# Two-layer cross attention on one core: TensorE's work grouped by tile shape, with projections at three places of a unit

## The chip, the cores and the metric

The kernel runs on one core of a Trainium2 chip. Its time is device microseconds, the median of several executions. Engines are named as in the profile: PE is TensorE (PEld its weight loads), DVE is VectorE, ACT is ScalarE, POOL is GpSimd, and SP is SyncE, which here issues nearly all DMAs. They wait for each other by semaphores.

## The reference

Two cross-attention layers run one behind the other over 8 batches of 56 query rows against a context of 1500 rows, hidden size 512, 32 heads of 16.

```python
# layer 0: K and V are projections of the context
Q = (x @ Wq.T + bq); K = (ctx @ Wk.T + bk); V = (ctx @ Wv.T + bv)      # split in 32 heads of 16
attn = softmax(where(mask0, Q K.T / 4, -inf)) V
x = layernorm(x + attn @ Wo.T + bo) * ln_g + ln_b
# layer 1: K and V are the context itself
z = layernorm(x) * gamma + beta
Q = z @ Wq1.T
out = x + softmax(where(mask1, Q ctx.T / 4, -inf)) ctx @ Wout.T
```

## The kernel before

**Units.** The work is cut into 64 units, named (layer, ct, b): a layer, one of four tiles of 128 channels (8 heads), and a batch. The table `PLAN` lists the units in order with, for each of the six groups (`G = 6`) of a unit, a list of tokens. All engines walk the same table, each doing its part of each token, so the table alone sets every engine's order. A turn of 8 units (`turn_of(b)`) handles layer 0 of batch b + 1 and layer 1 of batch b interleaved and is repeated six times. `first_units` and `last_units` write out the ends, here the first stretch and the tail.

**One unit on TensorE** (`unit`, `behind`). Each group scores 250 of the 1500 context rows against 8 heads x 56 queries: `score` issues 16 matmuls, 8 on array rows 0 to 63 and 8 on rows 64 to 127 (4 heads in each half, shape 64 x 125 with 224 columns). Values are split into a high and a low part, so a score is the sum of three products; the fourth, `max_rows` by `max_keys`, subtracts each row's maximum and adds the mask. In a unit's first group this fourth product is a pass of its own ("max"), since the maxima come last. ScalarE then takes the exponential of each of the group's two tiles into a ring of four (`probs`). `weigh(u, g)` multiplies a group's exponentials with the values, as 16 instructions of 32 columns of the array each (125 x 32). `total` ("sum") adds the exponentials up with ones in the same 32-column shape, 32 instructions; most of the additions were made before by GpSimd (`add_up`).

**Rounds** ("R"). Maxima are found a unit ahead: `max_round(u + 1, r)` computes raw products for 500 context rows with 2 matmuls of 500 columns on the two 64-row halves. VectorE takes the row maximum of each half (`take_max`, two instructions for each). A unit has six rounds. Round r + 1 waits for VectorE at each half (`s_red`), since each half has a single PSUM bank. After six rounds VectorE reduces to `max_cols`, TensorE transposes it (`turn`, 112 x 128, line 707), and VectorE copies it to `max_rows` (`set_rows`).

**Jobs.** Other TensorE work shares two PSUM banks (`job_ps`) in the order of the table (`Banks`): K(n, b) and V(j, b), the key and value projections of the next batch (12 matmuls of 500 or 512 columns on the full array each, some 2.7 us), "sum", the transpose, "out" (output projection), "z" and "Q1" (to layer 1). ScalarE empties V and the high part of K, VectorE the low part of K (`key_lo_part`).

**Elsewhere.** "split" cuts a piece of the next context into high (ScalarE) and low (VectorE, line 966). "spread" has GpSimd write the next unit's queries block by block (`blk_hi`, `blk_lo`). `divide` on VectorE is four instructions behind the sum. "centre", "scale", "normalise" are the layer norms on VectorE, with GpSimd's power in between.

The waits that tie a group to those before it are these, in `score` and in ScalarE's loop (n counts score tiles, two a group; `SC` is 3, the number of score banks; `RING` is 4).

```python
if passes[0] == 0 and n + RG > SC:
    pe.wait_ge(s_exp, n + RG - SC)          # score: a free bank
...
act.wait_ge(s_score, n + 1)
if n >= RING:
    act.wait_ge(s_pv, u * G + g - 1)        # exponential: group g - 2 has been weighted
```

Of the kernel before, what the change touches and what calls it, by code (L numbers as in the profile page):

```python
# [18 lines left out]
F32 = mybir.dt.float32  # L19
# [17 lines left out]
RG = 2  # L37
# [38 lines left out]

LN = ("centre", "scale", "normalise")
OPEN = ["spread", "R", "max", "sum"]
# [3 lines left out]
def group(*tokens):  # L82
    return ["weigh"] + list(tokens)


def plain(open_=OPEN, **at):

    return [list(open_)] + [group(*at.get(f"g{g}", ("R",))) for g in range(1, G)]


def first_units():

    return [((0, 0, 0), plain(("spread", K(4, 0), "R"), g1=(K(5, 0), "R"), g5=("R", K(6, 0)))),
            ((0, 1, 0), plain(g1=("R", K(7, 0)), g3=("R", K(8, 0)))),
            ((0, 2, 0), plain(("spread", "max", K(9, 0), "sum", "R"), g1=(K(10, 0), "R"), g3=("R", K(11, 0)), g4=("R", "split", "split", "q0"),
                              g5=("R", "split", "split"))),
            ((0, 3, 0), plain(("spread", "max", "sum", "split", "split", K(0, 1)), g1=("split", "split", "R", V(0, 1)),
                              g2=("split", "split", "R", K(1, 1), V(1, 1)), g3=("split", "split", "R", V(2, 1)), g4=("R", K(2, 1)), g5=("R", V(3, 1), "R"))),
            ((0, 0, 1), [["max", "sum", V(4, 1)], group(V(5, 1), ("out", 0, 0), *LN), group(V(6, 1), V(7, 1), "z"),
                         group("Q1", "spread", V(8, 1), "R", V(9, 1), "R"), group("R", V(10, 1), "R"), group("R", K(3, 1), "R", V(11, 1))])]  # L100
# [15 lines left out]


def last_units(b):

    c = b + 1  # L120
    rest = [((0, 3, c), plain(g5=("R", ("out", 1, b - 1)))),
            ((1, 2, b), plain(g2=("R", ("out", 0, c)), g3=(LN[0], "R", LN[1]), g4=("R", LN[2]), g5=("z", "R", "Q1"))),
            ((1, 3, b), plain()),
            ((1, 0, c), plain(g5=("R", ("out", 1, b)))), ((1, 1, c), plain()), ((1, 2, c), plain()),
            ((1, 3, c), [["max", "sum"]] + [group()] * (G - 1))]
    head = turn_of(b)[:4]
    head[3] = ((0, 2, c), plain(g3=(K(11, c), "R")))
    return head + rest
# [82 lines left out]
def cross_attention(nc, x, xT, ctx, ctxT, mask0, mask1, mask0T, mask1T,  # L211
# [4 lines left out]
    with stack:  # L216
# [423 lines left out]
        def _(pe):  # L640
# [222 lines left out]
            for u in range(NU):  # L863
                unit(u)
# [400 lines left out]
```

## Time and profile before

| | us |
|---|---|
| median of 3 runs | 1543.79 (1543.25 to 1544.99) |
| profiled execution, its own time | 1546.18 |
| its span in the trace | 1544.4 |
| TensorE busy | 1486.3 (96%) |
| VectorE busy | 908.1 (59%) |
| GpSimd busy | 680.4 (44%) |
| ScalarE busy | 585.4 (38%) |

TensorE counts as busy while a matmul of it is in flight, and matmuls overlap: steps are best read from start to start. The mean granted clock of TensorE over the span is 0.976 of full speed.

### The profile page before, as it was taken

The page shows a single profiled execution, that of the slowest core. Times are in us where ns is not written, and L with a number is a line of the kernel's source. Part 1 is how long each engine was busy: PE and PEld are TensorE (multiplying, and loading weights), DVE is VectorE, ACT ScalarE, POOL GpSimd, SP SyncE. Part 2 cuts the span into 40 slices and gives each one's busy share as a digit, 9 for nine tenths or more (in the row PEclk, how much of TensorE's full clock was granted, in tenths as well). Part 3 has the DMA queues.
Part 4 walks back from the last instruction along what each step waited for, and adds up shares of the span by engine and source line. Part 5 has one row for each costly group of instructions (what it writes and reads, how often), then busy time and mean ns, then how long its engine had stood idle before and what let it go on. Part 6 is the DMA issues. An engine that isn't in the chain of part 4 may idle for free.

```text
span 1544.4 us, 42586 instructions
## 1 busy us (share of the span) xinstructions
PE 1486.3 (96%) x18048; PEld 1148.9 (74%) x18048; DVE 908.1 (59%) x2292; ACT 585.4 (38%) x1194; POOL 680.4 (44%) x662
## 2 busy tenths in 40 slices
PE   5998999999999999999999999999999999999897
PEld 3776777877787777777777777777777877787775
DVE  4255535677356763568536783568636686366663
ACT  3233313443244433444334442344334443343233
POOL 0234223563346532465335552456325563356464
PEclk9999889999999999999999999999999999999798
DMA  9644431335413552145702556134711456012220
GB/s 338 235 149 164 170 113 70 115 127 196 169 62 115 193 210 101 61 145 181 268 27 90 172 196 222 52 115 141 240 54 61 145 166 228 1 62 83 93 79 25
DMA packets 117289, 209.66 MB, mean 136 GB/s; under 512 B 9724, under 2 KB 90492, under 8 KB 116508
## 3 DMA queue, kind: packets, MB, share of 16 engines
q1 hardware_dynamic: 116988, 206.60, 39.2%
q8 instruction: 143, 2.34, 0.7%
q14 instruction: 46, 0.38, 0.1%
q10 hardware_dynamic: 112, 0.34, 0.1%
HBM read 153.96 MB, written 76.57 MB: 149 GB/s over the span
## 4 chain that ended last, share of the span: by engine, by line
PE 90%; DVE 5%; DMA 3%; issue 1%; ACT 1%; POOL 0%; POOLq 0%; SPq 0%; ACTq 0%; DVEq 0%
PE sc_ps L741 23%; PE job_ps L664 18%; PE job_ps L677 18%; PE pv_ps L762 12%; PE max_ps L701 11%; PE job_ps L777 4%; PE job_ps L807 2%; PE job_ps L789 2%; DVE max_ps L979 2%; DVE xt_lo L966 1%; DMA wk_lo<-weights 1%; DMA weights<-in_Wk0T_dram 1%; DMA weights<-in_Wv0T_dram 1%; PE job_ps L707 0%; DVE norm L1087 0%
## 5 line engine op out<-in xcount | busy, mean ns | idle before, releaser
L979 DVE CUSTOM_DVE_ANT_0 max_ps<-max_ps,bias_row 112x500 f32<-112x500 f32 x768 | 506.9, 701 | 346.6 <-PE max_ps L701 345.8
L935 ACT ACTIVATE probs<-sc_ps 125x448 f32<-125x448 f32 x768 | 380.5, 542 | 414.5 <-PE sc_ps L741 378.1
L1199 POOL TENSOR_TENSOR acc<-acc,probs 125x448 f32<-125x448 f32 x384 | 442.7, 1178 | 124.1 <-ACT probs L935 124.1
L1199 POOL TENSOR_TENSOR acc<-probs 125x448 f32<-125x448 f32 x128 | 147.3, 1171 | 369.8 <-ACT probs L935 369.8
L741 PE MATMUL sc_ps<-max_rows,max_keys 64*125 64x224 f32 x1536 | 230.3, 272 | 2.0 <-DVE max_rows L991 1.5
L762 PE MATMUL pv_ps<-probs,vals 125*32 125x112 f32 x6144 | 230.1, 267 | 1.7 <-issue 1.1
L741 PEld LDWEIGHTS sc_ps<-max_rows,max_keys 64*125 64x125 f32 x1536 | 175.8, 188 | 6.4 <-issue 2.2
L677 PE MATMUL job_ps<-wv_hi,xt_hi 128*125 128x512 f32 x384 | 162.9, 424 | 8.7 <-ACT vals L890 5.5
L762 PEld LDWEIGHTS pv_ps<-probs,vals 125*32 125x32 f32 x6144 | 135.9, 110 | 46.7 <-issue 2.9
L664 PE MATMUL job_ps<-xt_hi,wk_hi 128*128 128x500 f32 x384 | 158.9, 414 | 4.2 <-DVE xt_lo L966 4.2
L875 ACT ACTIVATE key_hi<-job_ps,cols 128x500 fp32r<-128x500 f32 x96 | 65.1, 678 | 247.1 <-PE job_ps L664 189.8
L890 ACT ACTIVATE vals<-job_ps 125x512 f32<-125x512 f32 x96 | 57.1, 597 | 253.8 <-PE job_ps L677 253.8
L677 PE MATMUL job_ps<-wv_lo,xt_hi 128*125 128x512 f32 x384 | 153.2, 399 | 0.0
L677 PE MATMUL job_ps<-wv_hi,xt_lo 128*125 128x512 f32 x384 | 153.2, 399 | 0.0
L664 PE MATMUL job_ps<-xt_lo,wk_hi 128*128 128x500 f32 x384 | 150.1, 391 | 0.0
L664 PE MATMUL job_ps<-xt_hi,wk_lo 128*128 128x500 f32 x384 | 149.8, 390 | 0.0
L1175 POOL TENSOR_TENSOR blk_hi<-q_hi,hmask 128x224 fp32r<-128x224 f32 x64 | 37.5, 586 | 249.0 <-PE sc_ps L741 214.0
L741 PE MATMUL sc_ps<-blk_hi,key_hi 64*125 64x224 f32 x768 | 130.2, 294 | 1.7 <-issue 1.7
L741 PE MATMUL sc_ps<-blk_hi,key_lo 64*125 64x224 f32 x792 | 124.7, 273 | 0.0
L741 PE MATMUL sc_ps<-blk_lo,key_hi 64*125 64x224 f32 x768 | 120.0, 271 | 0.0
L741 PE MATMUL sc_ps<-blk_hi,mem_hi 64*125 64x224 f32 x672 | 112.0, 289 | 0.0
L979 DVE DVE_READ_ACCUMULATOR2_ANT chunk_max<- 112x1 f32 x768 | 108.4, 141 | 0.0
(92 smaller groups left out, 2372.3 us busy)
## 6 DMA issues: line engine op xcount, KB each, us to landing
vals<-in_ctx_dram SPq DMA_DIRECT2D x32, 750.0 KB
context_turned<-in_ctxT_dram SPq DMA_DIRECT2D x7, 3000.0 KB, 17.2
mem_hi<-context_hi SPq DMA_DIRECT2D x28, 750.0 KB, 6.7
xt_lo<-context_turned SPq DMA_DIRECT2D x21, 1000.0 KB, 5.2
context_hi<-xt_hi SPq DMA_DIRECT2D x21, 1000.0 KB, 4.2
context_lo<-xt_lo SPq DMA_DIRECT2D x21, 1000.0 KB, 7.7
mem_lo<-context_lo SPq DMA_DIRECT2D x27, 750.0 KB, 4.5
wo<-in_Wo0T_dram SPq DMA_DIRECT2D x8, 1024.0 KB, 8.1
```

The lines of the kernel that those rows point to most:

```text
L664: mm = pe.matmul(bank[:, 0:CW], x, y, start=k == 0 and m == 0, stop=k == KT - 1 and m == 2)
L677: mm = pe.matmul(bank[0:TP, :], x, y, start=k == 0 and m == 0, stop=k == KT - 1 and m == 2)
L701: pe.matmul(max_ps[h][0:PW, 0:CW], q2, keys[rows_of(h), c * CW:(c + 1) * CW], start=True, stop=True).then_inc(s_max, 1)
L741: mm = pe.matmul(sc_ps[(n + h) % SC][0:TP, jj * WH:(jj + 1) * WH], x[rows_of(h), :], y[rows_of(h), :], start=m == 0 and (jj == 0 or len(pa ...
L762: mm = pe.matmul(pv_ps[CG * p:CG * p + CG, 0:PW], vals[0:TP, v0, :], tile_of(n + h)[:, jj, q * PW:(q + 1) * PW], start=j == 0, stop=j == J ...
L777: mm = pe.matmul(bank[CG * p:CG * p + CG, 0:PW], vals[0:TP, ONES, :], x[h][:, jj, q * PW:(q + 1) * PW], start=n == 0 and jj == 0, stop=n = ...
L875: nc.scalar.activation(key_hi[:, ct % 2, c * CW:(c + 1) * CW], job_ps[banks.slot(key)][:, 0:CW], ACT.Identity, bias=cols[:, 1, ct:ct + 1]) ...
L890: nc.scalar.activation(e_flat[0:TP, j * H:(j + 1) * H], job_ps[banks.slot(key)][0:TP, :], ACT.Copy).then_inc(s_free_act, 1)
L935: nc.scalar.activation(tile_of(n).rearrange("p j c -> p (j c)"), sc_ps[n % SC][0:TP, 0:W], ACT.Exp).then_inc(s_exp, 1)
L979: nc.vector.tensor_tensor_reduce(out=bank, in0=bank, in1=bias_row[:, layer, c * CW:(c + 1) * CW], scale=1.0, scalar=FLOOR, op0=ALU.add, op ...
L1175: nc.gpsimd.tensor_tensor(blk_hi[:, par(u), :, :], q_hi[layer][:, ct, :].bitcast(F32).unsqueeze(1).to_broadcast(shape), m, ALU.mult).then_ ...
L1199: nc.gpsimd.tensor_tensor(acc[0:TP, h, :], first, probs[0:TP, n % RING * W:(n % RING + 1) * W], ALU.add).then_inc(s_acc, 1)
```

## The change

The table is written anew. The opening list of a unit holds two rounds, the maxima's pass directly before weighting, and the sum directly behind it; "divide", VectorE's part of the sum, becomes a token of its own. Projections stand only in groups 1, 3 and 5 (`one`, `two`, `three`), right behind the scores. A group that holds some does no weighting, and the next weighting takes all groups that are due. A round stands right ahead of the next scores. The last group has no round. "add" is VectorE's part of an output projection as a token of its own.

```diff
-OPEN = ["spread", "R", "max", "sum"]
+OPEN = ["spread", "R", "max", "weigh", "sum", "R", "divide"]
...
-def group(*tokens):
-    return ["weigh"] + list(tokens)
...
-def plain(open_=OPEN, **at):
+def plain(one=(), two=(), three=(), **at):
...
+    groups = [list(OPEN)]
+    for g in range(1, G):
+        stint = {1: one, 3: two, 5: three}.get(g, ())
+        groups.append((list(stint) or ["weigh"]) + ["R"] * (g < G - 1) + list(at.get(f"g{g}", ())))
+    return groups
...
-            ((0, 1, c), plain(g2=(K(7, c), "R"), g5=("R", K(8, c)))),
...
-            ((0, 2, c), plain(g5=("R", K(11, c)))),
...
+            ((0, 1, c), plain((K(7, c),), (), (K(8, c),))),
...
+            ((0, 2, c), plain((), (K(11, c),), (), g4=("split",), g5=("split",))),
...
-                behind_job(("Q1", c))
-                load_wo(Wo1T)
                 behind_scores(AT[1, 3, b])
                 load_mem_lo(0, c)
                 load_mem_hi(1, c)
+                behind_job(("Q1", c))
+                load_wo(Wo1T)
...
                     elif x == "weigh":
-                        weigh(u, g - 1)
+                        for n in range(weighed, u * G + g):
+                            weigh(*divmod(n, G))
+                        weighed = u * G + g
...
                     if g == 0 and u:
                         score(u, g, (0, 1, 2))
-                        weigh(u - 1, G - 1)
...
-                        if x == "R" or x in ("sum", "z", "Q1") or isinstance(x, tuple):
+                        if x in ("R", "divide", "z", "Q1") or isinstance(x, tuple) and x[0] != "out":
...
-                        if x == "sum":
+                        if x == "divide":
                             divide(u - 1, step)
```

In a turn, the units (1, 0, b), (0, 1, c) and (1, 1, b) now have one projection in group 1 (the first of them not for b = 0) and one in group 5; (0, 2, c), (1, 2, b) and (0, 3, c) have nothing in group 1 and something in group 3; (1, 3, b) and (0, 0, d) have two to four in each place. V(1, d) moves a unit ahead, and so does K(4, d). On GpSimd the two halves of "spread" are issued with one addition between them, and of the two additions of the last group but one the first is made in that group. ScalarE issues the masks' loads before the unit's last exponential and not behind it.

The order of TensorE at the opening of unit (0, 1, 4), before; L741 is scores, L762 weighting, L701 a round, L777 the sum:

```order
L741 MATMUL sc_ps<-blk_lo,key_hi 125x224 x2
L762 MATMUL pv_ps<-probs,vals 32x112 x8
L701 MATMUL max_ps<-mem_hi,blk_hi 112x500 x2
L741 MATMUL sc_ps<-max_rows,max_keys 125x224 x4
L777 MATMUL job_ps<-acc,vals 32x112 x8
L777 MATMUL job_ps<-probs,vals 32x112 x8
L741 MATMUL sc_ps<-blk_hi,key_hi 125x224 x2
```

and of the change (the same lines are 747, 768, 707, 783):

```order
L747 MATMUL sc_ps<-blk_lo,key_hi 125x224 x2
L707 MATMUL max_ps<-mem_hi,blk_hi 112x500 x2
L747 MATMUL sc_ps<-max_rows,max_keys 125x224 x4
L768 MATMUL pv_ps<-probs,vals 32x112 x16
L783 MATMUL job_ps<-acc,vals 32x112 x8
L783 MATMUL job_ps<-probs,vals 32x112 x8
L707 MATMUL max_ps<-mem_hi,blk_hi 112x500 x2
L747 MATMUL sc_ps<-blk_hi,key_hi 125x224 x2
```

Weighting of two groups and the sum stand together (x16 is two groups in this count), and the maxima's pass and a round have moved ahead of them; a second round has come behind the sum.

TensorE in groups 1 and 2 of the same unit, before; L664 is a key projection:

```order
L762 MATMUL pv_ps<-probs,vals 32x112 x8
L701 MATMUL max_ps<-mem_hi,blk_hi 112x500 x2
L741 MATMUL sc_ps<-blk_hi,key_hi 125x224 x2
L741 MATMUL sc_ps<-blk_hi,key_lo 125x224 x2
L741 MATMUL sc_ps<-blk_lo,key_hi 125x224 x2
L741 MATMUL sc_ps<-max_rows,max_keys 125x224 x2
L741 MATMUL sc_ps<-blk_hi,key_hi 125x224 x2
L741 MATMUL sc_ps<-blk_hi,key_lo 125x224 x2
L741 MATMUL sc_ps<-blk_lo,key_hi 125x224 x2
L741 MATMUL sc_ps<-max_rows,max_keys 125x224 x2
L762 MATMUL pv_ps<-probs,vals 32x112 x8
L664 MATMUL job_ps<-xt_hi,wk_hi 128x500
```

and of the change, from the round behind group 1's projection on:

```order
L707 MATMUL max_ps<-mem_hi,blk_hi 112x500 x2
L747 MATMUL sc_ps<-blk_hi,key_hi 125x224 x2
L747 MATMUL sc_ps<-blk_hi,key_lo 125x224 x2
L747 MATMUL sc_ps<-blk_lo,key_hi 125x224 x2
L747 MATMUL sc_ps<-max_rows,max_keys 125x224 x2
L747 MATMUL sc_ps<-blk_hi,key_hi 125x224 x2
L747 MATMUL sc_ps<-blk_hi,key_lo 125x224 x2
L747 MATMUL sc_ps<-blk_lo,key_hi 125x224 x2
L747 MATMUL sc_ps<-max_rows,max_keys 125x224 x2
L768 MATMUL pv_ps<-probs,vals 32x112 x16
L707 MATMUL max_ps<-mem_hi,blk_hi 112x500 x2
L747 MATMUL sc_ps<-blk_hi,key_hi 125x224 x2
```

The projection stands ahead of this piece, right behind the scores of group 1; there is no weighting between it and these scores, and the weighting of both groups follows.

VectorE at the opening of unit (1, 2, 3), before; L979 with its two rows is one half of a round, L991 the copying of the maxima, L1000 on the division:

```order
L983 TENSOR_REDUCE max_cols<-chunk_max 112x4
L991 TENSOR_TENSOR max_rows<-job_ps,pair_of 128x224
L959 SCALAR_TENSOR_TENSOR key_lo<-job_ps,cols,key_hi 128x500
L979 ISA max_ps,chunk_max<-max_ps,bias_row 112x500
L979 ISA chunk_max 112x1
L979 ISA max_ps,chunk_max<-max_ps,bias_row 112x500
L979 ISA chunk_max 112x1
L1000 RECIPROCAL recip<-job_ps 128x112
L1002 TENSOR_TENSOR job_ps<-job_ps,recip 128x112
L1006 TENSOR_SCALAR half<-job_ps,cols 128x56
L1008 TENSOR_TENSOR attn<-job_ps,half 128x56
L979 ISA max_ps,chunk_max<-max_ps,bias_row 112x500
```

and of the change (L993, L976, L1001, L989, L1010 in the same order):

```order
L993 TENSOR_REDUCE max_cols<-chunk_max 112x4
L976 TENSOR_TENSOR xt_lo<-xt_lo,xt_hi 128x500 x2
L1001 TENSOR_TENSOR max_rows<-job_ps,pair_of 128x224
L989 ISA max_ps,chunk_max<-max_ps,bias_row 112x500
L989 ISA chunk_max 112x1
L989 ISA max_ps,chunk_max<-max_ps,bias_row 112x500
L989 ISA chunk_max 112x1
L989 ISA max_ps,chunk_max<-max_ps,bias_row 112x500
L989 ISA chunk_max 112x1
L989 ISA max_ps,chunk_max<-max_ps,bias_row 112x500
L989 ISA chunk_max 112x1
L1010 RECIPROCAL recip<-job_ps 128x112
```

A split's low half has come ahead of the copying of the maxima, and two rounds, four halves, stand ahead of the division.

## Rows read from the trace of the kernel before

**Rows 1.** The page: busy time of TensorE, and the chain by engine

```profile
PE 1486.3 (96%) x18048; PEld 1148.9 (74%) x18048; DVE 908.1 (59%) x2292; ACT 585.4 (38%) x1194; POOL 680.4 (44%) x662
...
PE 90%; DVE 5%; DMA 3%; issue 1%; ACT 1%; POOL 0%; POOLq 0%; SPq 0%; ACTq 0%; DVEq 0%
```

**Rows 2.** Windows, three stretches: columns are us, busy us (instructions), clock, DMA

```profile
83.00:266.60 183.60, 172.64 (x1751) 132.98 (x1750) 93.45 (x220) 60.90 (x121) 63.34 (x62) 0.93 0.36 127
266.60:1337.00 1070.40, 1059.66 (x13224) 822.67 (x13223) 661.62 (x1663) 425.62 (x871) 496.89 (x482) 1.00 0.41 140
1337.00:1544.40 207.40, 188.43 (x2840) 148.31 (x2838) 122.52 (x339) 77.78 (x165) 108.73 (x108) 0.93 0.20 64
```

**Rows 3.** Timeline, TensorE around 871 us: start us, us, engine, line, operation

```profile
871.29 0.27 PE L741 MATMUL sc_ps<-blk_lo,mem_hi 64*125 64x224 f32 x2
871.40 0.27 PE L741 MATMUL sc_ps<-max_rows,max_keys 64*125 64x224 f32 x2
871.60 0.59 PE L762 MATMUL pv_ps<-probs,vals 125*32 125x112 f32 x16
872.12 0.48 PE L701 MATMUL max_ps<-key_hi,blk_hi 64*112 64x500 f32 x2
872.44 0.27 PE L741 MATMUL sc_ps<-blk_hi,mem_hi 64*125 64x224 f32 x2
872.54 0.27 PE L741 MATMUL sc_ps<-blk_hi,mem_lo 64*125 64x224 f32 x2
```

**Rows 4.** Timeline, TensorE around 614 us, the sum and the scores behind

```profile
614.21 0.59 PE L777 MATMUL job_ps<-acc,vals 125*32 125x112 f32 x16
614.62 0.57 PE L777 MATMUL job_ps<-probs,vals 125*32 125x112 f32 x16
615.12 0.37 PE L741 MATMUL sc_ps<-blk_hi,mem_hi 64*125 64x224 f32 x2
615.33 0.27 PE L741 MATMUL sc_ps<-blk_hi,mem_lo 64*125 64x224 f32 x2
```

**Rows 5.** Timeline, TensorE, two places: round behind projection, projection behind round

```profile
619.27 0.38 PE L664 MATMUL job_ps<-xt_hi,wk_lo 128*128 128x500 f32 x1
619.58 0.48 PE L701 MATMUL max_ps<-key_hi,blk_hi 64*112 64x500 f32 x2
...
630.49 0.50 PE L664 MATMUL job_ps<-xt_hi,wk_hi 128*128 128x500 f32 x1
630.82 0.39 PE L664 MATMUL job_ps<-xt_lo,wk_hi 128*128 128x500 f32 x1
631.05 0.39 PE L664 MATMUL job_ps<-xt_hi,wk_lo 128*128 128x500 f32 x1
```

**Rows 6.** Timeline, VectorE around 872 us: the division, then a round's two halves

```profile
871.24 0.86 DVE L1000 RECIPROCAL recip<-job_ps 128x112 f32<-128x112 f32 x1 [0.33 <-ACT job_ps L900]
...
872.90 0.68 DVE L979 CUSTOM_DVE_ANT_0 max_ps<-max_ps,bias_row 112x500 f32<-112x500 f32 x1
...
873.49 0.72 DVE L979 CUSTOM_DVE_ANT_0 max_ps<-max_ps,bias_row 112x500 f32<-112x500 f32 x1
```

**Rows 7.** TensorE's waits (us in all, times, longest); timeline around 1501 us

```profile
PE job_ps L707 <- DVE max_cols L983: 15.0, 8, 2.9
...
1500.95 0.47 PE L701 MATMUL max_ps<-xt_hi,blk_hi 64*112 64x500 f32 x2
1503.19 0.41 PE L707 MATMUL job_ps<-ident_r,max_cols 112*128 112x112 f32 x1 [1.77 <-DVE max_cols L983]
```

**Rows 8.** Windows, one stretch in the tail

```profile
1445.20:1462.20 17.00, 15.71 (x125) 13.78 (x129) 6.10 (x18) 2.05 (x6) 3.26 (x4) 0.50 0.14 42
```

**Rows 9.** Windows, one unit (1, 2, 3) of a turn

```profile
867.50:882.70 15.20, 14.97 (x254) 11.11 (x252) 13.07 (x33) 8.05 (x17) 9.69 (x10) 1.00 0.36 105
```

**Rows 10.** Page: the exponentials. View of line L966: the low splits, ns min/median/max

```profile
L935 ACT ACTIVATE probs<-sc_ps 125x448 f32<-125x448 f32 x768 | 380.5, 542 | 414.5 <-PE sc_ps L741 378.1
...
L966 DVE TENSOR_TENSOR xt_lo<-xt_lo,xt_hi x84: 667/957/1633, 145.7 to 1288.2; 128x500 fp32r<-128x500 f32 x84
```

More of the change, by code:

```diff
@@ L128, in last_units @@
-    return head + rest
+    return [((1, 0, b), plain((K(5, c), K(6, c)), (K(7, c),), (K(8, c),))),
+            ((0, 1, c), plain((), (), (K(9, c),))),
+            ((0, 2, c), plain((K(10, c), K(11, c)))),
+            ((0, 3, c), plain((), (("out", 1, b - 1),), g3=(("add", 1, b - 1),))),
+            ((1, 1, b), plain((), (("out", 0, c),), g3=(("add", 0, c), LN[0]), g4=(LN[1],), g5=(LN[2],))),
+            ((1, 2, b), plain((), ("z",), ("Q1",))),
+            ((1, 3, b), plain()),
+            ((1, 0, c), plain((), (("out", 1, b),), g3=(("add", 1, b),))), ((1, 1, c), plain()), ((1, 2, c), plain()),
+            ((1, 3, c), [["max", "weigh", "sum", "divide"]] + [["weigh"]] * (G - 1))]
@@ L934, in _ @@
                                 act.wait_ge(s_job, banks.done(("sum", u - 1)))
+                        if g == G - 1 and h == RG - 1:
+                            for one, batch in MASKS_IN.get(u + 1, ()):
+                                load_masks(act, one, batch)
                         nc.scalar.activation(tile_of(n).rearrange("p j c -> p (j c)"), sc_ps[n % SC][0:TP, 0:W], ACT.Exp).then_inc(s_exp, 1)
-                    if g == G - 1:
-                        for one, batch in MASKS_IN.get(u + 1, ()):
-                            load_masks(act, one, batch)
                     for x in AFTER[u][g]:
@@ L1152, in _ @@
                             keys.append(x)
-                        elif x[0] == "out":
-                            projected(x, step)
+                        elif x[0] == "add":
+                            projected(("out", *x[1:]), step)
                     if g == G - 1 and u + 1 < NU:
@@ L1163, in _, with spread @@
         def _(pool):
-            def spread_queries(u):
+            def spread(u, low):
                 layer, ct, b = UNITS[u]
@@ L1168, in spread_queries @@
                 m = hmask[:, 0:HG].unsqueeze(2).to_broadcast(shape)
[L1169 to L1176 removed]
+                if not low:
+                    if ct == 0 and layer == 0:
+                        pool.wait_ge(s_q0, 2 * b + 2)
+                    elif ct == 0:
+                        pool.wait_ge(s_free_dve, banks.freed(("Q1", b)))
+                    if u >= 2:
+                        pool.wait_ge(s_score, (u - 1) * TU)
+                    nc.gpsimd.tensor_tensor(blk_hi[:, par(u), :, :], q_hi[layer][:, ct, :].bitcast(F32).unsqueeze(1).to_broadcast(shape), m, ALU.mult).then_inc(s_blk, 1)
+                else:
+                    nc.gpsimd.tensor_tensor(blk_lo[:, par(u), :, :], q_lo[layer][:, ct, :].unsqueeze(1).to_broadcast(shape), m, ALU.mult).then_inc(s_blk, 1)
             pool.wait_ge(s_consts, CONSTS)
```

104 lines of the change are left out of this document (46 added, 58 removed).

## Prediction

> **What bounds the kernel now.** I read the page first. TensorE is busy 96% of the span, and the chain of waits that ended last runs through it for 90% [rows 1]. It works for four consumers whose loads are far smaller, so the first question is what TensorE's own time is made of, and the second where it stands still. For the first I read TensorE's timeline at 0.01 us, from start to start, since starts are recorded and ends modelled.
>
> Steady steps: a pair of score matmuls follows the one before in 0.11 us (871.29 to 871.40), a projection matmul in 0.23 (630.82 to 631.05) [rows 3, 5]. Whenever the tile shape of the array changes (64-row halves for scores and rounds, 32-column quarters for weighting and sum, the full array for projections) two things are added. The step out is longer: score to weighting 0.20 instead of 0.11, so +0.09; projection to round 0.31 instead of 0.23 (619.27 to 619.58), so +0.08 [rows 3, 5]. And the first step within the new shape is longer: first score pair 0.21 instead of 0.11, so +0.10; first projection 0.33 instead of 0.23, so +0.10 [rows 4, 5]. For weighting, a block alone takes 0.52 to the next start (871.60 to 872.12); the sum, which is two such blocks in one shape, takes 0.91 (614.21 to 615.12), so the second block adds 0.39 and the first carries 0.13, which is 0.11 on the way out and some 0.02 on the way in [rows 3, 4]. Scores right behind a round (872.44 to 872.54) show a plain 0.10: between those two nothing changes [rows 3]. A round after weighting takes 0.32 to the next start, and every round of this kernel stands behind a change of shape [rows 3]. Its 500 columns should need what a projection of 500 columns needs, 0.23, so I read 0.09 of it as the same first step.
>
> The Trainium skill, TensorEngine Tiling (Array Packing), Key Properties, says that changing the tiling mode, "not just tile", drains TensorE; by that rule, the steps out agree, and a round beside scores costs no drain. TensorE: Matmul & The Clock Gate, LDWEIGHTS, gives columns / 1.2 ns for a weight load, an estimate of 93 ns for a round's 112 columns: by it the longer first steps are a load that nothing hides, and a round behind scores would lose its own.
>
> The second question by the windows: before 83.0 us the loads and the first projections run, and the change leaves them alone. From there 183.6 us to 266.6, 1070.4 for the six turns and what lies between, 207.4 for the tail [rows 2]. The mean clock of TensorE is 0.93 in the first and last of these, so half clock is met there. The tail's worst stretch lies at 1445.2 to 1462.2, 17 us at 0.50 [rows 8].
>
> **The change, part by part.** *Changes of shape.* Counted over the program order from the first projections on, a change of shape occurs 1193 times before and 822 times after. TensorE leaves the 64-row shape 546 times, now 395; the 32-column shape 446, now 271; the full array 186, now 141. It enters the 64-row shape 546 times, now 395; the 32-column one 446, now 271; the full one 185, now 140. Saved, by the prices above: out 151 x 0.09 + 175 x 0.11 + 45 x 0.08 = 36.4; in 151 x 0.10 + 175 x 0.02 + 45 x 0.10 = 23.1; together **60 us**. No matmul is added or taken away. The one price without a row is that of a round behind scores (62 places): if the excess is the round's own, 6 us less. I take the projection's rate, since columns and clock are the same.
>
> *Rounds no longer stand right before the transpose of the maxima.* Where nothing else lay between, the transpose waited for VectorE: eight times, 15.0 us, each 2.24 from the round's start to the transpose [rows 7]. Now the last round stands in group 4, with scores and a weighting block behind: 0.32 + 0.97 + 0.52 = 1.81 until the transpose is due (0.97 is seven steps of 0.11 between score pairs and the step out of 0.20), so 0.43 remains, in each unit whose last group has no projection: two in each of six turns, eight others.
>
> *A new wait behind the division.* VectorE takes a round in 1.3 us and divides in 1.66 [rows 6]. Before, the division lay between the first and the second round, which are 3 us apart on TensorE. Now two rounds stand in the opening group and the division follows the second. In a unit whose group 1 has no projection TensorE comes from the second round to the fourth by two groups of 0.97 + 0.52 + 0.32 = 1.81, so in 3.6 us; VectorE needs some 0.5 until it starts (of the 2.24 of rows 7 what two halves and the reduction leave), 1.3 for the second round, 1.66 for the division, 1.3 for the third: 4.8. The fourth round waits 1.2, and scores behind a round whose halves come apart take, as an estimate, 0.2 longer: 1.4. With a projection of 2.8 us in group 1 all of it is hidden. Behind the waiting round are queued the next scores and, by them, ScalarE's exponentials. Units without: three in each of six turns, nine others.
>
> *A split near the turn of a unit.* One now stands in group 5 of (0, 2, b). VectorE's low half takes 0.96 in the median [rows 10] and is queued ahead of the copying out of the maxima, for which the last pass of the first scores waits; ScalarE makes the high half only after two exponentials. I take 1.1 a turn, bounded by 0 (cover by weighting, transpose and scores) and 2.
>
> *The six turns.* Blocks at the prices above sum to 14.0 for a unit (1, 2, b) that takes 15.2 [rows 9], the true 1.9 of its output projection included, where the rest is TensorE waiting for VectorE at a round; taken so, the four units from (0, 2, b + 1) to (1, 3, b) hold 4.2 us of waits a turn. After: 3 x 1.4 + 2 x 0.43 + 1.1 = 6.2, and 0.4 before a projection that needs a late split: 6.6. That is 2.4 more a turn, **+14**.
>
> *The first stretch.* Blocks there sum to 157 us of the 183.6 [rows 2]; 26 are waits, half clock and the queue's start. I keep 11 of them (the first scores' wait, the layer norm of the first batch, an output projection's true length) and add 1.4, 2.2 (two splits in group 5 of (0, 2, 0)) and a part of the layer norm's chain that the projections no longer cover: **-13**. Bounds: 0, were every wait only moved, and -20.
>
> *The tail.* Blocks sum to 168 of 207.4, and 10 of the rest belong to the last unit, which keeps its order. Of the other 29 I count 26 as gone: the clock of 0.93 over the stretch is 0.07 x 207.4 = 14.5 us lost, 8.5 of them in 1445.2 to 1462.2 alone [rows 2, 8], and the rest are waits of transposes, rounds and the layer norm. New are eight waits of 1.4, seven of 0.43, and some 5 where the whole layer norm stands on VectorE between the rounds of (1, 1, 6) and the transpose, 19 in all. **-7**, with +6 and -15 as bounds.
>
> *Exponentials.* Weighting two groups at once holds back the exponential that reuses their tiles, and the scores after next need its first half. From the first block's end TensorE has 0.39 + 0.13 + 0.32 = 0.84 of other work before those scores; an exponential takes 0.54 [rows 10] and its start some 0.3 after the block. It comes out level, and I price it at nothing. If the hand-over takes 0.3 more, some 110 double blocks cost 33 us.
>
> *SyncE's and GpSimd's queues.* The loads on SyncE are moved behind jobs that are due as early or earlier. GpSimd's spreading is cut in two with an addition between, so that the sum's last addition comes ahead of the low half; nothing is added. I price both at nothing.
>
> Sum: -60 + 14 - 13 - 7 = **-66**. The profiled execution took 1546.2, so 1480; its median of runs stands 2.4 lower, so **1478 us**.
>
> **The rivals.**
> 1. *The forecast*, 1478, with 1460 to 1497 as its own range.
> 2. *The shape pays and little waits anew*: half clock goes, VectorE keeps up. Turns 0 instead of +14, first stretch -20, tail -15: 1478 - 14 - 7 - 8 = 1449. For it: over a whole unit VectorE has room. Against it: 4.8 against 3.6 is a matter of order, not of load.
> 3. *VectorE or the exponentials pace the units*: waits twice what I took, or the 33 us above: 1511. For it: in 867.5 to 882.7 VectorE is busy 13.07 of 15.2 us [rows 9].
> 4. *Slower than before*: the new waits at the fourth round bring half clock, as waits of some 2 us do now. Place: the 27 units without a projection in group 1. A stretch of 6.8 us at half clock costs 3.4; in all 27 that is 92, and 1478 + 92 = 1570. It decides from 20 of them on. Against it: 1.2 us is shorter than the waits of 1.77 and more at which the clock fell, and at some of these it did not.
> 5. *No change*: the longer steps belong to the semaphore wait at each block's head, and merging saves them only where it saves a wait; then -60 shrinks to -20 and the +14 stays, with little back elsewhere: 1540. Against it: scores behind a round begin with a wait too and show no extra [rows 3].
>
> **How the numbers follow.** Forecast 0.52, rival 2 0.18, rival 3 0.20, rival 4 0.06, rival 5 0.04. For 8 in 10 the range takes in half each of rivals 2 and 3: 1450 to 1512. A measurement of this kernel tells some 0.2% from no change. Faster takes cases 1 to 3 and half of 5: 0.92; within 0.2%: 0.02; slower: 0.06.
>
> **What would show it.** Right: double weighting blocks of 0.91 in the timeline; scores to round 0.11 and the round then 0.23; TensorE waiting for VectorE at the fourth round of units without a projection in group 1; transposes that wait 0.4 and not 1.8; a clock in the tail above 0.93. Wrong: a round behind scores still at 0.32; scores behind double blocks waiting for exponentials; half clock within the turns.

## The result, and the profile after

The changed kernel takes **1486.68 us** in the median of 4 runs (1484.37 to 1489.03), the kernel before 1543.72 beside it: a ratio of 0.9629, 95% interval 0.9614 to 0.9645, so 57 us less. The forecast was 1478. The profiled execution took 1486.52 us, its span is 1484.6 where it was 1544.4.

The page, TensorE's busy time and the chain by engine:

```profile
PE 1418.8 (96%) x18048; PEld 1132.1 (76%) x18048; DVE 880.3 (59%) x2292; ACT 588.2 (40%) x1194; POOL 678.1 (46%) x662
...
PE 81%; DVE 10%; DMA 4%; issue 3%; ACT 1%; POOL 0%; POOLq 0%; SPq 0%; ACTq 0%; DVEq 0%
```

TensorE's share is again 96%, of a span 60 us shorter, with the same 18048 matmuls; VectorE has gone from 5% to 10% of the chain and DMA from 3% to 4% [rows 1]. The same three stretches by windows (us, then busy us and instructions of PE, PEld, DVE, ACT, POOL, then clock):

```profile
84.00:248.30 164.30, 157.69 (x1736) 125.39 (x1734) 89.95 (x220) 61.22 (x121) 63.47 (x62) 0.98 0.40 139
248.30:1293.30 1045.00, 1022.26 (x13237) 822.86 (x13235) 639.65 (x1664) 429.08 (x872) 493.90 (x482) 1.00 0.42 143
1293.30:1484.60 191.30, 173.62 (x2844) 139.29 (x2842) 120.26 (x338) 76.87 (x164) 109.29 (x108) 0.97 0.22 69
```

Against [rows 2] the first stretch lost 19.3 us, the six turns 25.4, the tail 16.1, and the start took 1.0 more. The work in them is not quite the same: the projection K(4, 7), 12 matmuls of 0.23, stood in the tail and now stands in the last turn. On equal work the turns lost 28.2 and the tail 13.3.

The clock rose from 0.93 to 0.98 and 0.97 in the outer two. The time that these clocks cost, share by length, falls by 183.6 x 0.07 - 164.3 x 0.02 = 9.6 us in the first stretch and 207.4 x 0.07 - 191.3 x 0.03 = 8.8 in the tail. So, as an estimate, some 18 of the 57 us are half clock that is no longer met at the two ends. No experiment here separates this part from the rest.

The opening of unit (0, 1, 4), TensorE's timeline (start us, us, engine, line, operation):

```profile
779.86 0.27 PE L747 MATMUL sc_ps<-blk_lo,key_hi 64*125 64x224 f32 x2
779.97 0.39 PE L707 MATMUL max_ps<-mem_hi,blk_hi 64*112 64x500 f32 x2
780.20 0.37 PE L747 MATMUL sc_ps<-max_rows,max_keys 64*125 64x224 f32 x4
780.50 0.97 PE L768 MATMUL pv_ps<-probs,vals 125*32 125x112 f32 x32
781.29 0.57 PE L783 MATMUL job_ps<-acc,vals 125*32 125x112 f32 x16
781.67 0.57 PE L783 MATMUL job_ps<-probs,vals 125*32 125x112 f32 x16
782.17 0.48 PE L707 MATMUL max_ps<-mem_hi,blk_hi 64*112 64x500 f32 x2
```

Scores to round is 0.11 from start to start, and the round 0.23 to the next, where it was 0.32 behind weighting [rows 3]. Two weighting blocks take 0.79 and the two of the sum 0.38 and 0.50: one way out for four blocks.

A double block behind a group, later in the same unit:

```profile
787.43 0.27 PE L747 MATMUL sc_ps<-max_rows,max_keys 64*125 64x224 f32 x2
787.63 0.97 PE L768 MATMUL pv_ps<-probs,vals 125*32 125x112 f32 x32
788.53 0.48 PE L707 MATMUL max_ps<-mem_hi,blk_hi 64*112 64x500 f32 x2
788.93 0.37 PE L747 MATMUL sc_ps<-blk_hi,key_hi 64*125 64x224 f32 x2
789.14 0.27 PE L747 MATMUL sc_ps<-blk_hi,key_lo 64*125 64x224 f32 x2
```

The block takes 0.90 (0.91 forecast), but the round takes 0.40 instead of 0.32 and the first score pair 0.21 instead of 0.10: these scores had waited for their bank. ScalarE's exponential, which empties it, comes late; the experiment with shorter exponentials below bears this out.

Groups 1 and 2 of unit (0, 2, 4), which has no projection in group 1:

```profile
820.40 0.59 PE L768 MATMUL pv_ps<-probs,vals 125*32 125x112 f32 x16
821.31 0.48 PE L707 MATMUL max_ps<-mem_hi,blk_hi 64*112 64x500 f32 x1 [0.32 <-DVE chunk_max L989]
821.95 0.48 PE L707 MATMUL max_ps<-mem_hi,blk_hi 64*112 64x500 f32 x1 [0.15 <-DVE chunk_max L989]
...
823.22 0.49 PE L670 MATMUL job_ps<-xt_hi,wk_hi 128*128 128x500 f32 x1
```

The round's halves start 0.64 apart, each behind VectorE. From weighting to the projection it is 2.82, where the steps alone make 0.52 + 0.32 + 0.97 = 1.81. This is the wait that was forecast at the fourth round, here of 1.0.

The opening of unit (1, 2, 3), VectorE and then TensorE:

```profile
830.26 0.17 DVE L993 TENSOR_REDUCE max_cols<-chunk_max 112x4 fp32r<-112x12 f32 x1
830.35 0.72 DVE L976 TENSOR_TENSOR xt_lo<-xt_lo,xt_hi 128x500 fp32r<-128x500 f32 x1
831.42 1.20 DVE L976 TENSOR_TENSOR xt_lo<-xt_lo,xt_hi 128x500 fp32r<-128x500 f32 x1 [0.35 <-ACT xt_hi L892]
832.54 0.38 DVE L1001 TENSOR_TENSOR max_rows<-job_ps,pair_of 128x224 fp32r<-128x224 f32 x1
...
831.55 0.40 PE L707 MATMUL max_ps<-key_hi,blk_hi 64*112 64x500 f32 x2
832.97 0.48 PE L747 MATMUL sc_ps<-max_rows,max_keys 64*125 64x224 f32 x4 [1.02 <-DVE max_rows L1001]
```

A split waits for ScalarE, the copying of the maxima stands behind it, and the maxima's pass comes 1.42 behind the round and not 0.23: 1.2 lost, 1.1 forecast.

The opening of unit (1, 3, 3), a place on which the forecast said nothing; ScalarE's queue (ACTq), then TensorE:

```profile
865.50 0.50 ACTq L403 DMA_DIRECT2D max_keys<-mask_rows  x1
...
869.13 0.48 PE L707 MATMUL max_ps<-key_hi,blk_hi 64*112 64x500 f32 x2
869.92 0.48 PE L747 MATMUL sc_ps<-max_rows,max_keys 64*125 64x224 f32 x4 [0.31 <-DMA max_keys<-mask_rows]
```

The masks' load is issued 4.42 us ahead of the pass that reads it, and the pass still waits for it. In another turn the same load is a step of 5.61 us on the chain that ended last, and TensorE then falls to half clock for 3.4 us. That step of the chain, and by windows that whole unit, (1, 3, 1), beside (1, 3, 5), which had no such wait:

```profile
509.17 5.61 DMA max_keys<-mask_rows
```

```profile
511.80:553.40 41.60, 39.54 (x375) 31.49 (x373) 23.14 (x53) 13.44 (x26) 11.25 (x13) 0.96 0.53 180
...
1223.60:1261.80 38.20, 37.69 (x375) 30.22 (x373) 23.16 (x53) 13.43 (x26) 11.22 (x13) 1.00 0.60 202
```

TensorE's waits (us in all, times, longest):

```profile
PE max_ps L707 <- DVE chunk_max L989: 12.2, 50, 0.4
PE sc_ps L747 <- DVE max_rows L1001: 9.4, 8, 1.9
...
PE job_ps L713 <- DVE max_cols L993: 7.7, 20, 2.1
...
PE sc_ps L747 <- DMA max_keys<-mask_rows: 2.6, 4, 1.5
```

The transposes (last row but one) wait 20 times for 7.7 us, where it was 8 times for 15.0 [rows 7]. Ahead stand the new waits: at rounds, and at the maxima's pass. Of the 20, eighteen are of 0.19 to 0.23; the other two, of 2.1 and 1.9, stand at the ends of (0, 2, 0) and (1, 1, 6).

From the start of one transpose to that of the next, in us, the units of a turn:

| unit | before | after |
|---|---|---|
| (0, 1) | 18.28 | 17.50 |
| (0, 2) | 15.55, once 16.38 | 16.48 |
| (1, 2) | 15.26 | 16.49, once 18.04 |
| (0, 3), one V more now | 19.17, 19.5, 20.7, 21.9 | 21.09 |
| (1, 3), one V more now | 36.98, once 37.70 | 38.17 to 39.01, once 41.57 |
| (0, 0), one projection fewer now | 36.1 | 31.50 |
| (1, 0), one K fewer now | 21.24 | 17.47 |
| (1, 1), as before | 18.25 | 17.5 |

Of the units that hold the same work before and after, the first row, with projections at the change's places, gains 0.78, and the second, without one in group 1, loses 0.93. By the prices of the prediction the changes of shape that (0, 1) lost are worth 0.77.

Five units of the before column, one (0, 2), three (0, 3) and one (1, 3), ran 6.2 us longer together. After the change no unit (0, 2) or (0, 3) stands out, and the forecast had not counted on that. Two of the five had half clock, as their windows in the kernel before show (the clock is the third column from the end):

```profile
333.90:354.60 20.70, 20.57 (x261) 16.28 (x262) 16.27 (x36) 8.99 (x19) 12.07 (x11) 0.92 0.59 209
516.30:538.20 21.90, 20.24 (x263) 16.06 (x262) 15.62 (x38) 9.09 (x19) 11.73 (x11) 0.92 0.71 239
```

### The profile page after: what moved, and what is told of

Read it like the earlier page. It is cut to its first block, busy times and chain, and to the rows that moved or that the text cites. A ratio compares the mean times of both kernels' runs of the same rounds, so it can differ in the third digit from the quotient of the medians.

```text
span 1484.6 us, 42586 instructions
## 1 busy us (share of the span) xinstructions
PE 1418.8 (96%) x18048; PEld 1132.1 (76%) x18048; DVE 880.3 (59%) x2292; ACT 588.2 (40%) x1194; POOL 678.1 (46%) x662
## 4 chain that ended last, share of the span: by engine, by line
PE 81%; DVE 10%; DMA 4%; issue 3%; ACT 1%; POOL 0%; POOLq 0%; SPq 0%; ACTq 0%; DVEq 0%
PE sc_ps L747 19%; PE job_ps L670 18%; PE job_ps L683 17%; PE pv_ps L768 10%; PE max_ps L707 9%; DVE max_ps L989 5%; PE job_ps L783 4%; PE job_ps L795 2%; PE job_ps L813 2%; DVE recip L1010 2%; DMA max_keys<-mask_rows 1%; DVE xt_lo L976 1%; DMA wk_lo<-weights 1%; DVE chunk_max L989 1%; DMA weights<-in_Wk0T_dram 1%
## 5 line engine op out<-in xcount | busy, mean ns | idle before, releaser
L989 DVE CUSTOM_DVE_ANT_0 max_ps<-max_ps,bias_row 112x500 f32<-112x500 f32 x768 | 507.3, 701 | 302.1 <-PE max_ps L707 301.4
L747 PE MATMUL sc_ps<-max_rows,max_keys 64*125 64x224 f32 x1536 | 226.8, 270 | 12.1 <-DVE max_rows L1001 9.4
L768 PE MATMUL pv_ps<-probs,vals 125*32 125x112 f32 x6144 | 206.0, 265 | 0.6 <-ACT probs L948 0.5
L747 PEld LDWEIGHTS sc_ps<-max_rows,max_keys 64*125 64x125 f32 x1536 | 171.3, 186 | 17.8 <-DVE max_rows L1001 10.2
L683 PE MATMUL job_ps<-wv_hi,xt_hi 128*125 128x512 f32 x384 | 159.0, 414 | 9.8 <-ACT vals L900 7.6
L768 PEld LDWEIGHTS pv_ps<-probs,vals 125*32 125x32 f32 x6144 | 139.4, 110 | 32.3 <-issue 1.0
L747 PE MATMUL sc_ps<-blk_hi,key_hi 64*125 64x224 f32 x768 | 125.4, 287 | 0.7 <-ACT probs L948 0.7
L747 PE MATMUL sc_ps<-blk_hi,mem_hi 64*125 64x224 f32 x672 | 109.0, 287 | 2.4 <-DMA mem_lo<-context_lo 2.4
L989 DVE DVE_READ_ACCUMULATOR2_ANT chunk_max<- 112x1 f32 x768 | 108.9, 142 | 0.0
L969 DVE SCALAR_TENSOR_TENSOR key_lo<-job_ps,cols,key_hi 128x500 fp32r<-128x500 f32 x96 | 70.7, 737 | 63.7 <-ACT key_hi L885 62.8
```

The source lines that it names most:

```text
L683: mm = pe.matmul(bank[0:TP, :], x, y, start=k == 0 and m == 0, stop=k == KT - 1 and m == 2)
L747: mm = pe.matmul(sc_ps[(n + h) % SC][0:TP, jj * WH:(jj + 1) * WH], x[rows_of(h), :], y[rows_of(h), :], start=m == 0 and (jj == 0 or len(pa ...
L768: mm = pe.matmul(pv_ps[CG * p:CG * p + CG, 0:PW], vals[0:TP, v0, :], tile_of(n + h)[:, jj, q * PW:(q + 1) * PW], start=j == 0, stop=j == J ...
L969: nc.vector.scalar_tensor_tensor(out=key_lo[:, ct % 2, t], in0=job_ps[banks.slot(key)][:, 0:CW], scalar=cols[:, 1, ct:ct + 1], in1=key_hi[ ...
L989: nc.vector.tensor_tensor_reduce(out=bank, in0=bank, in1=bias_row[:, layer, c * CW:(c + 1) * CW], scale=1.0, scalar=FLOOR, op0=ALU.add, op ...
```

## The experiments

Each kernel was timed beside the kernel before. Differences to the changed kernel are worked out from the ratios to the kernel before, times 1543.7, since the runs of the kernel before moved between 1543.6 and 1546.0.

**The opening alone, in the kernel before.** Maxima's pass, weighting and sum together, one round, the rest as before.

```diff
-OPEN = ["spread", "R", "max", "sum"]
+OPEN = ["spread", "R", "max", "weigh", "sum"]
...
-                        weigh(u - 1, G - 1)
+                        if "weigh" not in AFTER[u][0]:
+                            weigh(u - 1, G - 1)
```

> The kernel before with only the opening of a unit altered: the maxima's pass and the first round move ahead of the last group's weighting, and the sum stands right behind it (60 units). All else, projections and single weighting blocks, stays. It has 118 changes of shape fewer: 59 times out of the 64-row shape and into the 32-column one and back, 0.32 us each by the prices of the prediction. Theory A (changes of shape cost what rows 3 to 5 show): 1543.7 - 19, and 0 to 3 back where the maxima's pass is now due earlier than its data, so 1525 to 1528 us. Theory B (the longer steps belong to the wait on a semaphore at a block's head): heads are as many as before, so 1540 to 1544.

Measured: 1532.78 us, 0.9925 (0.9911 to 0.9940), 12 us less. A unit (0, 1) went from 18.28 to 17.97: 0.31 for one change of shape out and back, as priced (0.32), although no block's own wait was taken away, which speaks for the shape and against semaphores. The total lies between the two values expected (16 to 19 less, or 0 to 4). Some 4 us of what lacks are at (0, 0), which takes 36.2 to 36.9 and gains nothing: its maxima's pass has moved ahead, and waits five times for the masks' load (2.9 us in all).

**Weighting always by single blocks, in the changed kernel.**

```diff
-        groups.append((list(stint) or ["weigh"])
+        groups.append(["weigh"] + list(stint)
```

> The changed kernel, but a group that holds projections weights first, so that no two groups are weighted together; rounds beside scores, the opening and the places of the projections stay. It has 110 changes of shape more, nearly all one out of and one into the 32-column shape: 109 x 0.13 and 15 x 0.09 = 15.5 us by the prices. Against that stands a wait that the prediction priced at nothing: behind a double block the round takes 0.40 instead of 0.32 to the next scores and these 1.06 instead of 0.96, 0.18 us in some 77 places of the trace of the changed kernel, 14 us. Theory A1 (that wait is the held-back exponential): it goes, and the time is 1486.7 + 15.5 - 14 = 1488 us, within 1485 to 1492. Rival A2 (it is something else, a slow step behind any long block): 1500 to 1503.

Measured: 1516.19 us, 0.9813 (0.9796 to 0.9829), 28 us more than the changed kernel. Neither value of mine is met. Changes of shape are 932 instead of 822, some 15 us by the prices; unit (0, 1) takes 18.00 (+0.50), half of it shape. The rest is order: with one weighting block fewer in the opening of unit (0, 1, 4) its second round comes 0.39 earlier, VectorE is not done with the first, the halves start apart, and the groups behind take 1.2 and 1.1 instead of 0.97. In (1, 3) the masks' wait grows from 2.6 to 8.1 us. A run that moves blocks is a test of the order too, so its sum does not settle what it was made for, and the shorter exponentials below do.

**A round between the two blocks of a double one.** The same blocks with the same semaphore waits in the program; only their neighbours differ.

```diff
                         for n in range(weighed, u * G + g):
                             weigh(*divmod(n, G))
+                            if n == weighed and n + 2 == u * G + g and tokens[i + 1:i + 2] == ["R"]:
+                                max_round(u + 1, r)
+                                r += 1
+                                taken = True
```

> The changed kernel, but where two groups are weighted together and a round follows, the round stands between the two blocks and not behind them (69 places). Same instructions, same waits at the same blocks; TensorE has 137 changes of shape more (822 to 959). Theory A (shape): 69 x (0.09 + 0.02 + 0.11 + 0.10) = +22 us, 1509 us. Theory B (waits at heads): no change, 1487. The exponential that the next scores need is released at the same point with the same 0.84 us of other work behind it, so that wait stays in both.

Measured: 1508.20 us, 0.9761 (0.9745 to 0.9777), 20 us more; the price of the shape says 22 for 137 more changes (68 times out and back, 0.32 each). Unit (0, 1) takes 17.79, +0.29; in (0, 2) the change costs only 0.02, since the transpose behind it waits for VectorE anyway (such waits fall from 7.7 us to 4.6). Rival 5, by which nothing would have changed here, is out.

**The division behind group 2's round where group 1 has no projection.**

```diff
-    groups = [list(OPEN)]
+    groups = [[x for x in OPEN if one or x != "divide"]]
...
+["divide"] * (g == 2 and not one)
```

> The changed kernel, but in the units whose group 1 holds no projection VectorE divides behind the fourth round (group 2) and not behind the second; TensorE's and ScalarE's orders are the same to the last instruction. Theory C (the fourth round's wait is a matter of order: VectorE needs 4.8 us where TensorE leaves 3.6): the wait of 1.0 to 1.15 us goes in 20 of the 27 units, where a projection or an output projection in group 3 covers the division, and is only moved in the 7 others: 1487 - 20 to -23 = 1464 to 1467 us, or some 1460 if all go. Rival D (VectorE's load paces these units): the wait turns up elsewhere in each, 1483 to 1488.

Measured: 1501.33 us, 0.9722 (0.9707 to 0.9736), 14 us more and not less. Units (0, 2) and (1, 2) gained what was claimed (16.48 to 15.47, 16.49 to 15.40), so the 1.0 there was the division's. But (0, 3) went from 21.09 to 22.3 in two turns and to 23.8 in four, where the clock fell behind the wait. The waits have a new first row:

```profile
PE job_ps L683 <- DVE attn L1018: 11.8, 6, 2.0
```

The sum sits in one of the two banks `job_ps` until the division is done; V(1) of group 3 needs that bank, six times. The tail lost some 9 us in two units, half clock among it.

**The same where no bank is wanted**: (0, 2, c), (1, 2, b) and (0, 3, 7) only.

```diff
-            ((0, 2, c), plain((), (K(11, c),), (), g4=("split",), g5=("split",))),
+            ((0, 2, c), plain((), (K(11, c),), (), late=True, g4=("split",), g5=("split",))),
```

> The kernel with the division moved for all 27 light units gained 1.0 in (0, 2, b) and 1.1 in (1, 2, b) as theory C said, lost 2.8 in (0, 3, b), where the second value projection waited for the PSUM bank of the sum that the late division had not freed (11.8 us of such waits), and some 13 in the tail. Here the division is late only in (0, 2, b), (1, 2, b) and (0, 3, 7), where no projection needs that bank. Theory C with that cause: 6 x (1.0 + 1.1) + 1.1 = 14 us faster than the changed kernel, 1472 to 1475 us at the level of the first runs. Rival D (load, not order): within 3 us of the changed kernel.

Measured: 1477.27 us (1472.73 to 1482.93), 0.9571 (0.9538 to 0.9603), 9 us less than the changed kernel. (0, 2) takes 15.44 in most turns, but (1, 2) 17.0 in three turns and 15.4 in the others: the wait for the split is still there, and in those three the clock falls behind it, for 1.6 us each. The runs of this one kernel lie 10 us apart. Such falls may be a part of that, but only one run was traced.

**A split out of group 5 of (0, 2, c) into group 3 of (1, 2, b).**

```diff
-            ((0, 2, c), plain((), (K(11, c),), (), g4=("split",), g5=("split",))),
+            ((0, 2, c), plain((), (K(11, c),), (), g4=("split",))),
```

> The changed kernel, with the split of group 5 of (0, 2, b) moved to group 3 of (1, 2, b). In the trace of the changed kernel the first pass of maxima in (1, 2, b) waits 1.2 us for the copying behind that split. Theory E (the split ahead of the copying is the whole wait): 6 x 1.2 + a stretch of half clock = 7 to 9 us faster, 1478 to 1480. Rival F (VectorE then is late for the rounds of (1, 2, b) instead, as it is the busiest unit for it): 1484 to 1487.

Measured: 1488.66 us, 0.9638 (0.9622 to 0.9654), level. (1, 2) fell by some 0.76 in each turn, yet (1, 3) rose to 40 to 42 us in five of six. The waits name who took it:

```profile
PE job_ps L713 <- DVE max_cols L993: 10.9, 20, 2.1
PE sc_ps L747 <- DMA max_keys<-mask_rows: 9.1, 5, 2.3
...
PE sc_ps L747 <- DVE max_rows L1001: 3.3, 2, 1.9
```

The maxima's pass waits 6.1 us less for VectorE, and 6.5 more for the masks, 3.2 more at the transposes. In five turns the masks' load takes 5.7 to 6.4 us from issue to the waiting pass, longer than in the changed kernel; why is not shown.

**V(1, d) two groups later, so that the masks' load has a projection as cover.**

```diff
-            ((0, 3, c), plain((), (V(0, d), V(1, d)), (K(0, d),),
+            ((0, 3, c), plain((), (V(0, d),), (V(1, d), K(0, d)),
```

> The changed kernel, with V(1, d) moved from group 3 of (0, 3, b) to group 5, ahead of K(0, d). The masks' DMA can start only when the last scores of (0, 3, b) are made, lands some 4 us later, and the maxima's pass of (1, 3, b), now due 1.1 us after the transpose, waits 0.6 for it in most turns and 1.8 in one. With 2.8 us more work in between the wait goes. Theory G (the moved pass uncovered the DMA): 6 x 0.6 + 1.2 + up to 2 of half clock = 4 to 7 us faster, 1480 to 1483. Rival H (what was covered in group 3 is uncovered instead): 1487 or slower.

Measured: 1483.12 us, 0.9610 (0.9596 to 0.9624), 3 us less, at the edge of what was expected and with an interval that overlaps the changed kernel's (0.9614 to 0.9645). The trace is plainer: no wait for the masks is left, and every (1, 3) takes 38.2; (0, 3) takes 0.6 more, and one (1, 2) met half clock. The load's issue and the pass in unit (1, 3, 3):

```profile
863.03 0.50 ACTq L403 DMA_DIRECT2D max_keys<-mask_rows  x1
...
869.74 0.40 PE L747 MATMUL sc_ps<-max_rows,max_keys 64*125 64x224 f32 x4
```

6.7 us lie between them now, and no wait.

**Shorter exponentials behind the blocks.** This kernel leaves out half of the columns of the first exponential of groups 2 and 4 of every unit.

```diff
+                        part = slice(0, W // 2 if h == 0 and g in (2, 4) else W)
```

> The changed kernel with part of the work left out: the first exponential of groups 2 and 4 of each unit is taken over half of its columns only, which makes it some 0.19 us shorter. It is the one that the scores behind a double block wait for: 68 places, 11.7 us more than a plain round and plain scores. Theory A1 (these scores wait for the held-back exponential): 11 to 13 us faster, 1474 to 1476. Rival A2 (the cost sits in TensorE itself behind a long block): no change beyond 3 us. The single-block kernel could not tell: it lost more to VectorE than this wait is worth.

Measured: 1478.91 us, 0.9586 (0.9567 to 0.9606), 7 us less, between the two values expected. What rounds and scores behind double blocks take beyond the prices fell from 11.7 to 0.3 us over 68 places; (0, 1) takes 17.32 and (0, 0) 31.14 (17.50 and 31.50). The place of the second fence above, in this kernel:

```profile
782.40 0.97 PE L768 MATMUL pv_ps<-probs,vals 125*32 125x112 f32 x32
783.30 0.48 PE L707 MATMUL max_ps<-mem_hi,blk_hi 64*112 64x500 f32 x2
783.62 0.27 PE L747 MATMUL sc_ps<-blk_hi,key_hi 64*125 64x224 f32 x2
783.73 0.27 PE L747 MATMUL sc_ps<-blk_hi,key_lo 64*125 64x224 f32 x2
```

Round 0.32, scores 0.11. Not all of it reaches the total: transposes wait 10.4 us instead of 7.7, and the clock falls in three units (1, 2), 4.0 us in all, where the changed kernel has two such falls in its turns.

**Late division and late V(1, d) together, and then the moved split as well.** Two kernels, the edits as above.

> The division late in (0, 2, c), (1, 2, b) and the tail's (0, 3, 7), and V(1, d) late in (0, 3, c). If the two gains are of separate waits they add: 9 us of the first and 4 of the second, from 1487 to 1473 to 1475. If they share their cover (the division's gain comes out as half clock at (1, 2, b), and the later projection shifts the loads) 1477 to 1481. In the trace: no row of TensorE waiting for the masks, unit (0, 2, c) at 15.4.

> The same with the split of (0, 2, c)'s group 5 moved to group 3 of (1, 2, b). Alone it took 0.76 a turn out of (1, 2, b) and gave it back in (1, 3, b), where the masks' wait grew. If that wait was the only reason, it now pays 4 to 5 us more: 1468 to 1471. If the gain is given back in another way, since VectorE is loaded in (1, 2, b) with the late division there, it is level with the kernel without the move, 1473 to 1476, with longer waits for the last maxima at the transposes.

Measured: 1471.50 us (1470.29 to 1472.39), 0.9519 (0.9506 to 0.9532), and **1467.31 us** (1466.80 to 1468.06), 0.9491 (0.9478 to 0.9504): 17 and 21 us less than the changed kernel. The first two edits give more together than the 9 and 3 each gave alone; no turn meets half clock any more. The moved split, worth nothing alone, is worth 4 here: (1, 2) takes 14.7 instead of 15.4 in every turn but the first (13.6 instead of 14.5), and no masks' wait eats it. The six turns of the last kernel, and its waits:

```profile
249.70:1276.10 1026.40, 1013.28 (x13236) 820.16 (x13235) 637.59 (x1664) 429.38 (x872) 494.52 (x482) 1.00 0.43 146
```

```profile
PE job_ps L713 <- DVE max_cols L993: 10.6, 20, 2.1
...
PE max_ps L707 <- DVE chunk_max L989: 7.3, 31, 0.4
...
PE sc_ps L747 <- DVE max_rows L1001: 3.3, 2, 2.0
```

18.6 us of the turns are gone by three tokens' places. This version beats both kernels.

## Why the forecast came out as it did

The mechanism and the side were right; the time was 8.7 us over the forecast, and two steps that were priced at nothing, or not named, were not nothing. Of the 8.7, some 2.4 are the allowance for the kernel before, whose profiled execution stood above its median; that of the changed kernel did not (1486.52 and 1486.68).

**Changes of shape, -60: right.** The blocks took what they were priced at, and two experiments give 0.31 and 0.29 in unit (0, 1) for one change out and back, priced 0.32 for weighting between scores (0.09 + 0.02 + 0.11 + 0.10). The 60 us as a whole are these prices times the counts; no run measures them apart from the rest. The round behind scores takes 0.23, which settles the one price without a row. The Trainium skill, TensorEngine Tiling (Array Packing), Key Properties, counts a drain for a change of tiling mode and none for another tile; the trace agrees, at 0.11 from scores to round and 0.20 from scores to weighting. The 93 ns that the prediction estimated for a round's weight load, from the Trainium skill, TensorE: Matmul & The Clock Gate, LDWEIGHTS, stand against 169 ns for that load in the trace of the kernel before (line 701, mean), and for the load the measurement decides. What was drawn from it, that a round behind scores sheds its longer first step, came out: 0.32 became 0.23.

**The wait at the fourth round: right in place, a third too dear.** 1.0 instead of 1.4. Over the 18 of the turns that is 7 us, over all 27 some 11. Moving the division took it away, so the cause was the order round, division, round.

**The transposes: right in place and in size, the total by luck.** 20 waits were forecast, of 0.43 each, and 20 found. In the twelve units of the turns the transpose starts 2.24 or 2.25 behind the round, as forecast; of the 0.43, some 0.17 are lost at round and scores already, and the rest at the transpose. That 7.7 us in the list stand near the forecast 8.6 is chance: two of the 20 waits, of 2.1 and 1.9, have other causes, the layer norm in the case of the second.

**The split near the turn: right**, 1.2 for 1.1. Its removal gave 0.76 only, because the transposes wait more when VectorE's work moves nearer to them.

**The exponentials behind double blocks: wrong, priced at nothing.** The step that failed is "It comes out level": by it the hand-over took 0.3 from the block. Rounds and scores lose 0.17 at a place on average, 11.7 us over 68 places, and the shortened exponential removes all but 0.3. Two numbers that are level, with one of them an estimate, are no cover; rival 3's 33 us overstated it, since TensorE loses only what goes beyond the cover.

**The masks' load: not priced at all.** The load has stood ahead of the last exponential since the change, but the pass that reads it has moved ahead of the weighting: in units (1, 3) it was due 5.5 us behind the issue, and is now due 3.9 behind it (without the wait). I had moved the pass in my own account and had not asked what else it reads than the maxima. It cost 5.4 us over four of six turns (the units (1, 3) above 38.2, one fall of the clock included), and hid the gain of the moved split.

**Half clock in the turns.** I gave it a rival at 27 places and 0.06. It came at two places, one behind a wait of 1.03 us for VectorE and one behind a wait of 1.54 for the masks. The kernel before had met half clock in its turns at two places as well, behind waits of 1.76 and 1.66. So the turns meet it no more often than before, and rival 4 is out.

By stretches, the 60 us of shape divide by the counts of the traces into 7, 46 and 7. Turns -46 + 14 = -32, and -28.2 measured on equal work, 4 us short: 8 us of exponentials (those that a transpose's wait does not cover), 5.4 of masks and 1.5 of half clock, against 7 that the fourth round did not cost and 6.2 of longer units that went; some 2 are unexplained. First stretch -7 of shape and -13, measured -19.3; here the sum was near for a wrong reason in part, since the terms that the prediction lists (26 less 11, 1.4 and 2.2) leave under 12 and not 13. Tail -7 and -7, measured -13.3 on equal work. In both, the forecast took waits and half clock together, and no experiment takes them apart. The tail holds what was forecast: the layer norm on VectorE between the rounds and the transpose of (1, 1, 6), there with a load behind it and then half clock.

```profile
1382.50 0.29 PE L713 MATMUL job_ps<-ident_r,max_cols 112*128 112x112 f32 x1 [1.92 <-DVE max_cols L993]
1385.15 0.37 PE L747 MATMUL sc_ps<-blk_hi,mem_hi 64*125 64x224 f32 x2 [2.36 <-DMA mem_lo<-context_lo]
```

## What to carry to other kernels

On an engine that is 96% busy, price every neighbour change of its work from start to start; here 371 changes of tile shape were priced at 60 us, and two experiments on their number gave 0.31 and 0.29 of the 0.32 priced for a pair. When a step is moved ahead, list everything it reads, not only the operand it was known to wait for: the maxima's pass also read a DMA. And an edit that comes out level alone may have paid and been eaten by the next wait: take that wait away and try it again.

## What the runs showed of the hardware

A wait of one length did not always have one result for the clock. The maxima's pass of unit (1, 2) waited 1.02 us at 832.97 and ran on at full clock, and 1.03 at 1009.84 with half clock behind it: 3.4 us at 0.50.

```profile
1009.84 0.66 PE L747 MATMUL sc_ps<-max_rows,max_keys 64*125 64x224 f32 x4 [1.03 <-DVE max_rows L1001]
...
1010.00:1013.40 3.40, 3.40 (x56) 2.78 (x58) 1.07 (x4) 1.36 (x4) 0.00 (x0) 0.50 0.17 39
```

With the division late the same unit fell in three turns of six, and when the masks' wait a unit further on was gone as well, in none of six, though the wait itself was the same 1.0. The two whole units (1, 2, 3) by windows, the clock in the third column from the end; first with the division late alone, then with both:

```profile
829.30:846.30 17.00, 15.76 (x254) 12.32 (x254) 12.72 (x35) 7.53 (x17) 10.91 (x11) 0.90 0.05 12
```

```profile
822.70:838.10 15.40, 14.18 (x253) 11.03 (x254) 12.69 (x35) 7.47 (x17) 10.86 (x11) 1.00 0.05 11
```

What decides between the two is left open.

In the changed kernel the masks' load took 4.3 to 5.6 us from issue to the pass that waited for it. In the kernels with single blocks and with the moved split it took up to 6.6 and 6.4. A lead of 6.7 us was enough in all six turns of the kernel with V(1, d) late.
